# The order of the experts at the start of a vision tower's second mixture of experts, and its stores

## The chip, the core and the metric

The kernel runs on one core of a Trainium2 chip. The metric is the device time of one execution in microseconds (us), of which the median over several executions is taken. The engines are named as in the profile: PE (matrix products), PEld (its weight loads), DVE (vector engine), ACT (scalar engine, activations), POOL (GpSimd), SP (the engine that issues the DMAs; SPq is its sequencer). SBUF is the on-chip memory, PSUM the eight banks that PE writes its sums to.

## The reference

The whole program is a small vision tower of two layers on 16 images of 49 tokens (784 tokens of 256 features): patch embedding, attention, a mixture of 32 experts, attention again, and a second mixture of experts with 8 routed experts of width 128, of which each token takes 2, and one shared expert that every token takes. Only the second mixture is touched here. Its input is the normed stream, and its result is added to the stream `h`:

```python
scores = sigmoid(x @ router_weight.T)                      # 784 x 8
choice = scores + correction_bias
group_scores = top_k(choice.reshape(-1, 2, 4), 2)[0].sum(-1)
masked = where(best group only, choice, 0.0)
topk_idx = top_k(masked, 2)[1]
topk_w = take_along_axis(scores, topk_idx)
topk_w = topk_w / (topk_w.sum(-1, keepdims=True) + 1e-20)
comb = (one_hot(topk_idx, 8) * topk_w[..., None]).sum(1)    # 784 x 8, weights of the experts
g = einsum('th,ehi->tei', x, w_gate)
u = einsum('th,ehi->tei', x, w_up)
y = einsum('tei,eih->teh', silu(g) * u, w_down)
routed = einsum('teh,te->th', y, comb)
shared = (silu(x @ sw_gate) * (x @ sw_up)) @ sw_down
h = h + routed + shared
```

## The kernel before

The kernel is written by hand as one program for each engine. The order on an engine is the order in which the code stands, and engines meet at semaphores: `then_inc` raises one when an instruction has ended, `wait_ge` waits for a value. There is no scheduler.

The second mixture is dense: every expert is computed for all 784 tokens, in two halves `h` of 392 tokens (four of the eight tiles each). The expert's weights lie in two buffers that take turns (`w1_high`, `w1_low`, `buf` 0 and 1). Every product is made of three, of a high and a low part of each operand. For one expert and one half the work is one *half-step*:

- PE `gate_up(buf, h)` (L1761): 12 products of 392 columns into the PSUM banks 2h (gate) and 2h+1 (up).
- ACT `gate_silu` (L1311): the activation of the gate into `silu1[h]`.
- DVE, for a routed expert only (L1106): `silu1[h]` times the expert's weight for each token. Tokens lie along the columns here, so the weights have to be spread to all 128 partitions (`comb_b`, which lies in the tile `room`).
- DVE (L1084): times the up part, from PSUM. ACT `hidden_high` (L1308): the high part of it. DVE (L1086): the low part, which raises `hid1_ready`.
- PE `down(buf, h)` (L1771): 12 products of 256 columns, added to the sums in the PSUM banks 4 and 5 (h = 0) or 6 and 7 (h = 1). Tokens lie along the partitions here. All nine experts add to the same sums. ACT clears these banks ahead of the first (L1303), which PE waits for (`sums_cleared`).

POOL splits the weights of each expert into high and low parts (L1406, L1408). It waits for the loads, for the last `gate_up` that reads the buffer, and for the last `down` that does.

The shared expert is first, since it needs no weights from the router. While PE works on it, DVE makes the router's choice (L1034 to L1074). PE then turns `comb` (L1787), DVE copies it out of PSUM (L1096), SP stores it to DRAM (L615), and SP loads it back spread to all partitions, two experts in a transfer (`spread_weights`, L622). With these, the first routed expert's hidden rows are weighted. From then on PE runs `gate_up` and `down` of the halves in turn, in a loop of four passes of two experts each. At the end DVE waits for the last `down`, adds the four pairs of banks and stream tiles (L1112), and SP stores the output in two transfers (L636), one for each image of a pair.

Of the kernel before, what the change touches and what calls it, by code (L numbers as in the profile page):

```python
# [8 lines left out]
F32 = mybir.dt.float32  # L9
# [8 lines left out]
P = 128  # L18
# [94 lines left out]
def vit_tower(nc, dram, out):  # L113
    ctx = ExitStack()
    with ctx:
# [289 lines left out]
        sums_cleared = sem("sums_cleared")  # L405
# [43 lines left out]
        def _(sp):  # L449
# [182 lines left out]
            spread_weights(E1 // 2 - 1)  # L632
# [12 lines left out]
        def _(ve):  # L645
# [407 lines left out]
            steps.do(nc.vector.tensor_scalar(choice[:], choice[:], 0.0, None, ALU.add))  # L1053
            for t in range(TILES):
                steps.mark(nc.vector.max(sorted1[:, t, :], choice[:, t, :]))
            steps.wait()
            for t in range(TILES):
                steps.mark(nc.vector.max_index(index1[:, t, :], sorted1[:, t, :], choice[:, t, :]))
            steps.wait()
# [9 lines left out]
            steps.do(nc.vector.tensor_reduce(total1[:], weight1[:], AX.X, ALU.add))  # L1069
            steps.do(nc.vector.tensor_scalar(total1[:], total1[:], 1e-20, None, ALU.add))  # L1070
# [3 lines left out]
            nc.vector.tensor_tensor(comb1[:].rearrange("p e t -> p t e"), picks1[:, :, 0, :], picks1[:, :, 1, :],  # L1074
                                    ALU.add).then_inc(comb_ready, 1)


            def joined(h):
                return (x.rearrange("p (m q) -> p m q", q=S) for x in (silu1[h][:], psum[:, 2 * h + 1, 0:HALF]))

            def hidden_parts(n, h):

                hidden, up = joined(h)
                nc.vector.tensor_tensor(hidden, hidden, up, ALU.mult).then_inc(product1_ready, 1)  # L1084
                ve.wait_ge(high1_ready, n + 1)
# [773 lines left out]
```

## Time and profile before

| | |
|---|---|
| three executions | 559.58, 559.66 and 560.79 us, median 559.66 |
| the profiled execution | 563.59 us, of which the trace spans 561.80 |
| PE busy | 406.5 us (72% of the span) |
| PE weight loads | 353.3 us (63%) |
| DVE busy | 365.4 us (65%) |
| ACT busy | 251.9 us (45%) |
| POOL busy | 243.6 us (43%) |
| DMA | 82.85 MB, 147 GB/s on the mean |
| second mixture of experts, first product to end of span | 471.7 to 561.8 us |

The shares are means over stages with different limits. The part of the program that is touched is the last 90 us; its stretches are in the first group of rows below. Columns named "busy (x)" hold busy us and the number of instructions; PEclk is the granted clock of PE as a share of 2.4 GHz.

### The profile page before, as it was taken

Reading aid. Unit: us, or ns where it says so; the run is one execution under the profiler, and the core shown is the slowest. Engines: PE = TensorE matmul, PEld = TensorE weight load, DVE = VectorE, ACT = ScalarE, POOL = GpSimd, SP = SyncE. Lnnn points to the kernel's source line nnn. Section 1 sums busy time; section 2 is a strip of 40 time slices with the busy share of each in tenths; the row PEclk is TensorE's granted clock in tenths of the full one; section 3 lists DMA queues with packets and bytes.
Section 4 is the critical chain, followed back from the end, with each engine's and each line's share of the span. In section 5 each row is a group of like instructions: output and inputs, shape, how many; then the busy total and the mean of one; then the engine's idle time right before and its main releaser. Section 6 shows DMA issues by size and latency. Waiting matters only on the chain.

```text
span 561.8 us, 9849 instructions
## 1 busy us (share of the span) xinstructions
PE 406.5 (72%) x3221; PEld 353.3 (63%) x3221; DVE 365.4 (65%) x841; ACT 251.9 (45%) x491; POOL 243.6 (43%) x243
## 2 busy tenths in 40 slices
PE   5899989865279999999915554663763456679991
PEld 4778877644179999999902233432443335679991
DVE  5667777664689999999945666556654425444442
ACT  1245555444348888888700242524334435122220
POOL 0104666655534544455678872474301005234410
PEclk9999999785579999999967677756766765889997
DMA  8995111111358999999663685545424111133201
GB/s 291 407 400 198 66 60 58 57 51 59 98 164 278 303 313 316 320 321 316 220 187 100 121 127 79 111 82 88 96 41 55 16 14 57 59 97 115 102 0 57
DMA packets 102238, 82.85 MB, mean 147 GB/s; under 512 B 69406, under 2 KB 74942, under 8 KB 102078
## 3 DMA queue, kind: packets, MB, share of 16 engines
q1 hardware_dynamic: 96062, 69.58, 42.4%
q0 software_dynamic: 6144, 12.87, 7.5%
q8 instruction: 17, 0.28, 0.2%
q14 instruction: 15, 0.12, 0.1%
HBM read 56.40 MB, written 29.94 MB: 154 GB/s over the span
## 4 chain that ended last, share of the span: by engine, by line
PE 50%; DVE 18%; DMA 10%; issue 7%; POOL 5%; ACT 4%; SPq 4%; DVEq 0%; POOLq 0%; ACTq 0%
PE psum L1458 38%; PE psum L1777 4%; DVE H L928 3%; POOL room L1367 2%; POOL spare L1367 2%; PE psum L1600 2%; DMA qkv_flat<-work 2%; SPq L568 2%; DMA ctx_flat<-CX 1%; PE psum L1506 1%; SPq L577 1%; DMA room<-comb_flat 1%; PE psum L1469 1%; DMA room<-expert_results,used_slots 1%; DMA y_rows<-ctx_flat 1%
## 5 line engine op out<-in xcount | busy, mean ns | idle before, releaser
L1458 PE MATMUL psum<-N_high,w_high 128*128 128x256 f32 (+1 forms) x264 | 84.4, 320 | 4.1 <-DVE N_low L873 3.0
L1341 POOL DMA_INDIRECT expert_rows<-row,slots x64 | 63.4, 991 | 50.1 <-issue 27.3
L1348 POOL TENSOR_TENSOR w_low<-gu_w,w_high 128x768 fp32r<-128x768 f32 x30 | 55.6, 1853 | 61.9 <-ACT w_high L1165 61.9
L1458 PE MATMUL psum<-N_low,w_high 128*128 128x256 f32 (+1 forms) x264 | 81.5, 309 | 0.0
L1458 PE MATMUL psum<-N_high,w_low 128*128 128x256 f32 (+1 forms) x264 | 80.8, 306 | 0.0
L1367 POOL DMA_INDIRECT spare<-expert_results,used_slots x48 | 50.4, 1050 | 13.9 <-issue 13.3
L1458 PEld LDWEIGHTS psum<-N_high,w_high 128*128 128x128 f32 x264 | 52.5, 199 | 4.4 <-issue 4.4
L1458 PEld LDWEIGHTS psum<-N_low,w_high 128*128 128x128 f32 x264 | 52.6, 199 | 0.0
L1458 PEld LDWEIGHTS psum<-N_high,w_low 128*128 128x128 f32 x264 | 52.5, 199 | 0.0
L1123 ACT ACT_TABLE_LOAD x35 | 44.9, 1283 | 9.2 <-DMA tok_b<-in_tok_b 8.6
L1458 PE MATMUL psum<-wqkv,NT 128*128 128x512 f32 (+1 forms) x64 | 35.8, 723 | 0.9 <-ACT NT L1242 0.9
L1458 PE MATMUL psum<-dn_high,hid_high 128*128 128x256 f32 x128 | 35.2, 286 | 1.6 <-DVE dn_low L886 1.6
L1458 PE MATMUL psum<-dn_low,hid_high 128*128 128x256 f32 x128 | 34.8, 282 | 0.0
L1458 PEld LDWEIGHTS psum<-NT,spare 128*128 128x128 f32 x256 | 30.6, 197 | 1.4 <-ACT NT L1134 0.7
L928 DVE SCALAR_TENSOR_TENSOR H<-spare,weights,H 128x256 f32<-128x256 f32 x48 | 23.3, 485 | 12.3 <-DMA spare<-expert_results,used_slots 10.9
L1458 PE MATMUL psum<-NT,spare 128*128 128x98 f32 x256 | 30.7, 277 | 0.5 <-ACT NT L1134 0.5
L1458 PEld LDWEIGHTS psum<-wqkv,NT 128*128 128x128 f32 x64 | 17.1, 281 | 18.4 <-issue 16.1
L1165 ACT CAST w_high<-gu_w 128x768 fp32r<-128x768 f32 x32 | 26.6, 834 | 3.7 <-DMA gu_w<-in_gu_w 2.6
L1458 PE MATMUL psum<-room,QK 32*64 32x98 f32 x256 | 7.7, 378 | 27.5 <-ACT QK L1246 27.5
L1406 POOL CAST w_high<-gu_w 128x512 fp32r<-128x512 f32 (+1 forms) x18 | 9.4, 523 | 40.4 <-PE psum L1777 30.9
L1600 PE MATMUL psum<-const,xrows 128*128 128x128 f32 x128 | 20.2, 282 | 9.0 <-DMA xrows<-expert_rows 9.0
L1389 POOL TENSOR_TENSOR residual<-N,bo 128x256 f32<-128x256 f32 x8 | 6.0, 748 | 47.0 <-DVEq L985 47.0
(217 smaller groups left out, 1077.4 us busy)
## 6 DMA issues: line engine op xcount, KB each, us to landing
gu_w<-in_gu_w SPq DMA_DIRECT2D x32, 384.0 KB, 4.2
expert_rows<-zeros SPq DMA_DIRECT2D x2, 4096.0 KB, 23.1
dn_w<-in_dn_w SPq DMA_DIRECT2D x32, 256.0 KB, 3.4
xrows<-expert_rows SPq DMA_DIRECT2D x32, 256.0 KB, 3.7
expert_results<-y_rows SPq DMA_DIRECT2D x32, 256.0 KB, 3.6
gu_w<-in_w SPq DMA_DIRECT2D x9, 384.0 KB, 3.1
room<-comb_flat SPq DMA_DIRECT2D x4, 784.0 KB, 5.7
qkv_flat<-work SPq DMA_DIRECT2D x8, 384.0 KB, 2.7
```

The lines of the kernel that those rows point to most:

```text
L568: sp.dma_start(QK_rows[t % 2][SLOT * im:SLOT * im + SLOT, n, :].rearrange("q (h d) -> q h d", d=HD), head_rows(t, im, n)).then_inc(qk_load ...
L928: ins = nc.vector.scalar_tensor_tensor(stream, gathered_rows[t % 3][:, k, :], weights[:, t, k:k + 1], stream, ALU.mult, ALU.add)
L1123: nc.scalar.activation(table_of[:, n:n + 1], cols("eps"), function)
L1165: nc.scalar.copy(gu_high[u][:], gu_w[u][:].rearrange("p k n -> p (k n)")).then_inc(gu_high_ready, 1)
L1341: pool.indirect_dma_start(table, bass.IndirectOffsetOnAxis(ap=slots[:, t, k:k + 1], axis=0), row[t % 2][:], None, bounds_check=E0 * ROWS - ...
L1348: nc.gpsimd.tensor_tensor(gu_low[u][:], gu_w[u][:].rearrange("p k n -> p (k n)"), gu_high[u][:].bitcast(F32), ALU.subtract).then_inc(gu_lo ...
L1367: pool.indirect_dma_start(gathered_rows[t % 3][:, k, :], None, results[0:rows, :], bass.IndirectOffsetOnAxis(ap=used_slots[:, t, k:k + 1], ...
L1389: nc.gpsimd.tensor_tensor(residual[t % 3][:], N[t % 2][:], bo1[:], ALU.add)
L1406: nc.gpsimd.tensor_copy(high, w1[u][:, lo:hi]).then_inc(high_step, 1)
L1458: mm = nc.tensor.matmul(dst, a, b, start=(n == 0), stop=(n == len(terms) - 1))
L1600: mm = nc.tensor.transpose(bank(u, 0)[:, f * CAP + c * P:f * CAP + (c + 1) * P], xrows[u][:, c, f * P:(f + 1) * P], cols("ident"))
L1777: mm = nc.tensor.matmul(psum[:, 4 + at // 2, (at % 2) * D:(at % 2 + 1) * D], a, b, start=False, stop=True, skip_group_check=True)
```

## The change

Expert order: routed expert 0 is now the first, the shared one the second, and routed experts 1 to 7 follow. The hidden rows of expert 0 are not weighted. Its sums are alone in the PSUM banks, and DVE adds them to the stream with the weight as a scalar of each partition, which `comb1` holds before it is turned (`add_first_expert`). The shared expert and the rest then start new sums in the same banks. The banks are no longer cleared by ACT: the first product into each bank starts it anew.

Router: DVE's work on the hidden rows of expert 0 stands between the steps of the choice. The sum of the two weights and the 1e-20 are one instruction where they were two. The first two experts' stages and the third's first stages are written out, and the loops have three passes instead of four. The first transfer of spread weights holds one expert instead of two.

End: the adds of half 0 wait only for the `down` of half 0, and the output is stored in three parts, of 4, 2 and 2 tiles, with two transfers each.

```diff
@@ SP
-            def spread_weights(n):
+            def spread_weights(first, experts):
-                at = bass.ds(n * (2 * TOKENS), 2 * TOKENS)
+                at = bass.ds(first * TOKENS, experts * TOKENS)
...
-            spread_weights(0)
+            spread_weights(1, 1)
             with sp.Fori(0, (E1 - 4) // 2) as i:
                 sp.wait_ge(comb_loaded, i * 16 + 16)
-                spread_weights(i + 1)
+                spread_weights(i * 2 + 2, 2)
...
-            sp.wait_ge(final_ready, TILES // 2)
-            for im in range(2):
-                sp.dma_start(out.rearrange("(t i) q f -> i q t f", i=2)[im],
-                             H[SLOT * im:SLOT * im + S, :, :]).then_inc(out_stored, 16)
-            sp.wait_ge(out_stored, 32)
+            for pairs, lo, hi in ((2, 0, 4), (3, 4, 6), (4, 6, 8)):
+                sp.wait_ge(final_ready, pairs)
+                for im in range(2):
+                    sp.dma_start(out.rearrange("(t i) q f -> i q t f", i=2)[im, :, lo:hi, :],
+                                 H[SLOT * im:SLOT * im + S, lo:hi, :]).then_inc(out_stored, 16)
+            sp.wait_ge(out_stored, 96)
@@ DVE
+            def weighted_hidden(n, h, w):
+                ve.wait_ge(silu1_ready, n + 1)
+                steps.do(nc.vector.tensor_tensor(silu1[h][:], silu1[h][:], w, ALU.mult))
+                hidden_product(n, h)
+                hidden_low(n, h)
+
+            def add_first_expert(h):
+                ve.wait_ge(down1_done, h + 1)
+                for t in range(HT * h, HT * (h + 1)):
+                    ins = nc.vector.scalar_tensor_tensor(H[:, t, :], psum[:, 4 + t // 2, (t % 2) * D:(t % 2 + 1) * D],
+                                                         comb1[:, 0, t:t + 1], H[:, t, :], ALU.mult, ALU.add)
+                ins.then_inc(first_added, 1)
...
-            steps.do(nc.vector.tensor_reduce(total1[:], weight1[:], AX.X, ALU.add))
-            steps.do(nc.vector.tensor_scalar(total1[:], total1[:], 1e-20, None, ALU.add))
+            ve.wait_ge(silu1_ready, 2)
+            hidden_product(1, 1)
+            steps.do(nc.vector.scalar_tensor_tensor(total1[:], weight1[:, :, 0], 1e-20, weight1[:, :, 1], ALU.add, ALU.add))
...
+            ve.sem_inc(comb_ready, 1)
             ve.wait_ge(comb_turned, 1)
-            nc.vector.tensor_copy(comb_T[:], psum[0:E1 * TILES, 0, 0:P]).then_inc(comb_copied, 1)
-            shared_hidden(1)
+            nc.vector.tensor_copy(comb_T[:], psum[0:E1 * TILES, 2, 0:P]).then_inc(comb_copied, 1)
+            for h in range(2):
+                add_first_expert(h)
+                ve.wait_ge(silu1_ready, h + 3)
+                hidden_product(h + 2, h)
+                hidden_low(h + 2, h)
+            ve.wait_ge(comb_loaded, 16)
+            for h in range(2):
+                weighted_hidden(h + 4, h, comb_b[:, TOKENS + h * HALF:TOKENS + (h + 1) * HALF])
...
-            ve.wait_ge(down1_done, 2 * (E1 + 1))
             for b in range(TILES // 2):
+                ve.wait_ge(down1_done, 2 * (E1 + 1) - (1 if b < TILES // 4 else 0))
@@ ACT
-            for b in range(4, 8):
-                ins = nc.scalar.copy(psum[:, b, :], zeros[:, 0:psum.shape[2]])
-            ins.then_inc(sums_cleared, 1)
@@ PE
             gate_up(0, 0)
             gate_up(0, 1)
             pe.wait_ge(hid1_ready, 1)
+            down(0, 0, alone=True)
+            pe.wait_ge(down1_split, 2)
+            gate_up(1, 0)
+            pe.wait_ge(hid1_ready, 2)
             pe.wait_ge(comb_ready, 1)
-            nc.tensor.transpose(psum[0:E1 * TILES, 0, 0:P], comb1[:].rearrange("p e t -> p (e t)"), cols("ident")
+            nc.tensor.transpose(psum[0:E1 * TILES, 2, 0:P], comb1[:].rearrange("p e t -> p (e t)"), cols("ident")
                                 ).then_inc(comb_turned, 1)
-            pe.wait_ge(sums_cleared, 1)
+            down(0, 1, alone=True)
+            pe.wait_ge(comb_copied, 1)
+            gate_up(1, 1)
+            pe.wait_ge(hid1_ready, 3)
+            pe.wait_ge(first_added, 1)
+            down(1, 0, alone=True)
+            pe.wait_ge(down1_split, 3)
+            gate_up(0, 0)
+            pe.wait_ge(hid1_ready, 4)
+            pe.wait_ge(first_added, 2)
+            down(1, 1, alone=True)
+            gate_up(0, 1)
+            pe.wait_ge(hid1_ready, 5)
             down(0, 0)
-            pe.wait_ge(comb_copied, 1)
-            with pe.Fori(0, E1 // 2) as i:
+            with pe.Fori(0, E1 // 2 - 1) as i:
```

On DVE, from the search for the eight largest values of each token to the first half's low part. `silu10` and `silu11` are `silu1` of the halves 0 and 1, likewise `hid1_low0`. Before:

```order
L1055 MAX sorted1<-choice 128x8 x8
L1058 MAX_INDEX index1<-sorted1,choice 128x8 x8
L1060 CAST index1f<-index1 128x16
L1064 TENSOR_TENSOR picks1<-const,index1f 128x128
L1066 TENSOR_TENSOR picked1<-picks1,sig1 128x128
L1068 TENSOR_REDUCE weight1<-picked1 128x16
L1069 TENSOR_REDUCE total1<-weight1 128x8
L1070 TENSOR_SCALAR total1<-total1 128x8
```

Now, from the same place on:

```order
L1086 MAX sorted1<-choice 128x8 x8
L1061 TENSOR_TENSOR silu10<-silu10,psum 128x392
L1091 MAX_INDEX index1<-sorted1,choice 128x8 x8
L1067 TENSOR_TENSOR hid1_low0<-silu10,hid1_high0 128x8x49
L1094 CAST index1f<-index1 128x16
L1098 TENSOR_TENSOR picks1<-const,index1f 128x128
L1100 TENSOR_TENSOR picked1<-picks1,sig1 128x128
L1102 TENSOR_REDUCE weight1<-picked1 128x16
L1061 TENSOR_TENSOR silu11<-silu11,psum 128x392
L1105 SCALAR_TENSOR_TENSOR total1<-weight1 128x8
```

The first half's two instructions on hidden rows stood behind the whole choice and now stand inside it; the second half's product does too.

On PE, at the end of the first expert's `gate_up` of half 1, with the semaphores that are waited for. Before:

```order
L1458 MATMUL psum<-N3_low,w1_high0 128x392
L1458 MATMUL psum<-N3_high,w1_low0 128x392
L1787 MATMUL psum<-const,comb1 64x128 [waits comb_ready,hidden1_ready]
L1777 MATMUL psum<-w1_high0,hid1_high0 128x256 [waits sums_cleared]
L1777 MATMUL psum<-w1_low0,hid1_high0 128x256
L1777 MATMUL psum<-w1_high0,hid1_low0 128x256
```

Now:

```order
L1483 MATMUL psum<-N3_low,w1_high0 128x392
L1483 MATMUL psum<-N3_high,w1_low0 128x392
L1802 MATMUL psum<-w1_high0,hid1_high0 128x256 [waits hidden1_ready]
L1802 MATMUL psum<-w1_low0,hid1_high0 128x256
L1802 MATMUL psum<-w1_high0,hid1_low0 128x256
```

The first `down` no longer stands behind the turning of `comb1`; 24 products (that `down` and the second expert's first `gate_up`) stand ahead of it now.

## Rows read from the trace of the kernel before

**Rows 1.** Busy time, granted clock and DMA by stretch (windows view).
```profile
core 0: us, PE busy (x) PEld busy (x) DVE busy (x) ACT busy (x) POOL busy (x), PEclk, DMA share, GB/s
471.70:478.40 6.70, 6.65 (x24) 6.33 (x24) 5.63 (x38) 4.46 (x8) 2.76 (x4) 0.65 0.23 70
478.40:483.30 4.90, 0.00 (x0) 0.00 (x0) 4.02 (x11) 0.92 (x2) 1.98 (x2) 0.99 0.00 0
483.30:486.60 3.30, 3.26 (x15) 3.26 (x16) 1.32 (x3) 0.53 (x1) 0.00 (x0) 0.50 0.04 8
...
492.20:495.40 3.20, 0.00 (x1) 0.00 (x0) 1.71 (x4) 0.92 (x2) 2.24 (x2) 1.00 0.46 139
...
496.80:500.30 3.50, 3.50 (x14) 3.50 (x13) 0.57 (x1) 0.31 (x1) 0.00 (x0) 0.51 0.20 82
500.30:546.80 46.50, 46.50 (x316) 46.28 (x316) 22.98 (x39) 13.39 (x26) 17.55 (x22) 1.00 0.21 68
546.80:551.80 5.00, 3.23 (x25) 2.82 (x24) 1.72 (x4) 1.03 (x2) 0.00 (x0) 1.00 0.00 0
```

**Rows 2.** Chain of waits from the router to the loop: start us, us, what.
```profile
476.73 1.20 DVE index L1058 x9
...
486.55 6.21 DMA room<-comb_flat
...
504.35 1.40 PE psum L1777 x12
...
507.90 1.40 PE psum L1777 x12
```

**Rows 3.** Timeline around the choice: start us, us, engine, line, operation, [idle before].
```profile
478.02 0.34 PE L1458 MATMUL psum<-N_high,w_low 128*128 128x392 f32 x1
...
479.33 1.26 POOL L1408 TENSOR_TENSOR w_low<-gu_w,w_high 128x512 fp32r<-128x512 f32 x1
479.34 1.28 DVE L1070 TENSOR_SCALAR total<-total 128x8 f32<-128x8 f32 x1
...
481.42 0.27 DVE L1074 TENSOR_TENSOR comb<-picks 128x64 f32<-128x64 f32 x1
...
483.34 0.42 PE L1787 MATMUL psum<-const,comb 128*64 128x128 f32 x1 [4.98 <-DVE hid_low L1086]
...
483.80 0.28 DVE L1096 COPY comb_T<-psum 64x128 f32<-64x128 f32 x1 [0.52 <-PE psum L1787]
```

**Rows 4.** Timeline of the last stage and the end.
```profile
546.79 0.28 PE L1777 MATMUL psum<-w_high,hid_high 128*128 128x256 f32 x1
...
546.99 0.50 ACT L1313 ACTIVATE silu<-psum 128x392 f32<-128x392 f32 x1 [1.14 <-PE psum L1458]
...
548.23 0.56 DVE L1084 TENSOR_TENSOR silu<-silu,psum 128x392 f32<-128x392 f32 x1
...
549.44 0.57 DVE L1086 TENSOR_TENSOR hid_low<-silu,hid_high 128x392 fp32r<-128x392 f32 x1 [0.65 <-ACT hid_high L1308]
550.06 0.38 PE L1777 MATMUL psum<-w_high,hid_high 128*128 128x256 f32 x1 [1.71 <-DVE hid_low L1086]
...
551.78 2.48 DVE L1112 TENSOR_TENSOR H<-psum,H 128x512 f32<-128x512 f32 x4 [1.77 <-PE psum L1777]
554.29 0.81 SPq L636 DMA_DIRECT2D out<-H  x2
```

**Rows 5.** Timeline: nearest DVE operations to the new adds.
```profile
455.91 0.48 DVE L994 SCALAR_TENSOR_TENSOR H<-Z,rstd_z,H 128x256 f32<-128x256 f32 x1
...
463.26 0.42 DVE L983 TENSOR_TENSOR Z<-psum,residual 128x256 f32<-128x256 f32 x1 [4.99 <-PE psum L1458]
```

**Rows 6.** Line L622's spread weights, from issue to landing.
```profile
DMA to landing us min/median/max: 4.3/5.7/6.2
```

**Rows 7.** Windows view while the output is stored, columns as in Rows 1.
```profile
556.00:558.00 2.00, 0.00 (x0) 0.00 (x0) 0.00 (x0) 0.00 (x0) 0.00 (x0) 0.50 0.45 136
558.00:560.00 2.00, 0.00 (x0) 0.00 (x0) 0.00 (x0) 0.00 (x0) 0.00 (x0) 0.50 0.47 161
```

More of the change, by code:

```diff
@@ L1073, in _ @@
             steps.do(nc.vector.tensor_tensor(flat, flat, repeat(weight1[:].rearrange("p t k -> p (t k)"), E1), ALU.mult))
[L1074 to L1085, printed above, removed]
-                nc.vector.tensor_tensor(hid1_low[h][:].rearrange("p t i q -> p (t i) q")[:, :, 0:S], hidden,
-                                        hid1_high[h][:].rearrange("p t i q -> p (t i) q")[:, :, 0:S].bitcast(F32),
-                                        ALU.subtract).then_inc(hid1_ready, 1)
@@ L1090, in shared_hidden @@
-            def shared_hidden(h):
-                ve.wait_ge(silu1_ready, h + 1)
-                hidden_parts(h, h)
-            shared_hidden(0)
-            ve.wait_ge(comb_turned, 1)
-            nc.vector.tensor_copy(comb_T[:], psum[0:E1 * TILES, 0, 0:P]).then_inc(comb_copied, 1)
-            shared_hidden(1)
-            with ve.Fori(0, E1 // 2) as i:
+            steps.mark(nc.vector.tensor_tensor(comb1[:].rearrange("p e t -> p t e"), picks1[:, :, 0, :], picks1[:, :, 1, :],
+                                               ALU.add))
@@ new lines, in _ @@
+            hidden_low(1, 1)
+            steps.wait()
+            ve.sem_inc(comb_ready, 1)
+            ve.wait_ge(comb_turned, 1)
+            nc.vector.tensor_copy(comb_T[:], psum[0:E1 * TILES, 2, 0:P]).then_inc(comb_copied, 1)
[7 more added lines that the diff above has]
+                weighted_hidden(h + 4, h, comb_b[:, TOKENS + h * HALF:TOKENS + (h + 1) * HALF])
@@ L1099, in _ @@
+            with ve.Fori(0, E1 // 2 - 1) as i:
                 steps.begin(i, 4)
-                ve.wait_ge(comb_loaded, i * 16 + 16)
+                ve.wait_ge(comb_loaded, i * 16 + 32)
                 for j in range(2):
                     for h in range(2):
-                        n = i * 4 + (2 + 2 * j + h)
-                        ve.wait_ge(silu1_ready, n + 1)
-                        w = comb_b[:, bass.ds(i * (2 * TOKENS) + (j * TOKENS + h * HALF), HALF)]
-                        steps.do(nc.vector.tensor_tensor(silu1[h][:], silu1[h][:], w, ALU.mult))
-                        hidden_parts(n, h)
@@ L1317, in _ @@
                 hidden_high(h, h)
-            with act.Fori(0, E1 // 2) as i:
+            for e in range(1, 3):
+                for h in range(2):
+                    later_hidden(2 * e + h, h)
+            with act.Fori(0, E1 // 2 - 1) as i:
                 for j in range(2):
                     for h in range(2):
-                        n = i * 4 + (2 + 2 * j + h)
-                        act.wait_ge(hid1_ready, n - 1)
-                        gate_silu(n, h)
-                        act.wait_ge(down1_done, n - 1)
-                        hidden_high(n, h)
+                        later_hidden(i * 4 + (6 + 2 * j + h), h)
         @block.gpsimd
@@ L1769, in gate_up, with down @@
                 mm.then_inc(gu1_ready, 1)
-            def down(buf, h):
+            def down(buf, h, alone=False):
                 w_high, w_low = (x[buf][:, KD * 2 * I1:NW] for x in (w1_high, w1_low))
```

43 lines of the change are left out of this document (33 added, 10 removed).

## The prediction, made before the changed kernel was run

> **What bounds the kernel now.** I read the windows view of the last 90 us first. PE is busy throughout 500.3 to 546.8 at a granted clock of 1.00, its upper level of 2.4 GHz, with DVE busy 22.98 of 46.5 us: the loop is bound by PE [rows 1]. Nothing in the change makes a product cheaper, so a gain can only come from the ends of this stage. There PE stands still from 478.4 to 483.3 and from 492.2 to 495.4, and it runs at the lower level (0.50 and 0.51, 1.2 GHz) from 483.3 to 486.6 and from 496.8 to 500.3, each time after one of these gaps [rows 1].
>
> The chain of waits names what fills the gaps. The first is the router's choice: PE is done with both halves of `gate_up` at 478.36, the choice ends at 481.69, and the first `down` and the transpose stand behind it [rows 3]. The second is the round trip of the weights through DRAM: `comb_T` is copied by 484.08, the spreading starts at 486.55 and lands 6.21 later [rows 2, 3]. In the loop one half-step takes 507.90 - 504.35 = 3.55: 1.40 for `down` and so 2.15 for `gate_up` [rows 2]. At the end come a gap of 1.71, the last `down`, 2.48 us of adds and the store [rows 4].
>
> **The first stages, step by step, on the clock of the trace.** I walk the new order with the old durations.
>
> - The search for the maxima ends at 476.71, just ahead of the row at 476.73 [rows 2]. The product on hidden rows (0.56, [rows 4]) goes in: 477.3. The index search takes 1.20 [rows 2]: 478.5. The low part, 0.57 [rows 4]: 479.1. PE had finished at 478.36 [rows 3], so its first gap shrinks to 0.8, and `down` starts at 479.15 instead of 483.4. ACT's high part lies beside the index search. The 2.1 us of clearing on ACT that are gone lay beside PE's slow first `gate_up` and were worth nothing.
> - PE: `down` to 480.55, `gate_up` of the shared expert's half 0 to 482.7.
> - DVE: a price stands in the old row that depends on POOL. The addition of 1e-20 to 8 elements took 1.28, started 0.01 after POOL's split of 1.26 and ended with it [rows 3]. POOL starts this split when PE leaves `gate_up`, which doesn't move, so at 479.33 another small DVE instruction is caught (the comparison that makes `picks1`) until about 480.6. From there six small steps of 0.2 to 0.3, the second half's product (0.56) and its low part (0.57) lead to 483.7, where `comb_ready` is raised. Without the stall it would be 482.7. I take 483.7, as the row of the stall is there. The second gap is then 1.05.
> - The transpose starts at 483.75, 0.41 later than the 483.34 of before [rows 3]. `comb_T` is ready at 484.5. PE goes on with `down` of half 1 (485.25) and the shared `gate_up` of half 1 (487.4).
> - New on DVE: 4 adds of expert 0's sums for each half, 128x256, one source in PSUM and a scalar for each partition. No row shows this form. Nearest are the same operation from SBUF at 0.48 and a plain add from PSUM at 0.42 [rows 5]; from above, four adds of 512 columns took 2.48 [rows 4]; from below, pipelined adds of 0.36 each would make 1.45. I take 4 x 0.48 = 1.92, the row of the same operation. Then product, ACT's high part and low part, from 548.23 to 550.01 = 1.78 [rows 4]. Together 3.70 for each half against PE's 3.55: for two half-steps DVE sets the pace, barely. 484.5 + 3.70 = 488.2; PE's third gap is 0.85. Next 491.9; PE's `gate_up` ended at 491.8; fourth gap 0.15, fourth `down` at 491.95.
> - The weights of routed expert 1 are first wanted when the activation after 491.8 ends (0.50, [rows 4]), at 492.35. The spreading starts 2.47 after the copy, as before (484.08 to 486.55), so at 486.95, and has landed by 493.15 even at 6.2, the longest of the four old ones of double the size [rows 6]. The half's chain would then end at 495.5, just when PE has finished `gate_up` of half 1. So the round trip is covered on both counts, and `down` five starts at 495.5.
> - From there on 12 half-steps of 3.55 = 42.6 lead to the seventeenth `down` at 538.1; it started at 546.79 [rows 4]. **First term: 8.7 us.** It consists of some 5.3 us of gaps and two slow stretches (3.3 and 3.5 us at half the rate, worth about 1.65 each) [rows 1]. That PE keeps its upper level across gaps of 1.05 and less is drawn from the gap of 1.71 with the stretch at 1.00 around it [rows 1, 4].
>
> Queues that the steps pass: SP's next weight load (expert 4 of the new count) stands behind the first spreading and is issued some 2 us earlier than before; POOL needs it at 495.5 for a product at 503.9. POOL's split of the third expert waits for `down` two, which now ends at 485.25, and its 1.2 us of work end 3 us ahead of PE's need. The spreading of the next two experts, issued by 493.2, lands by 499.4 at the longest, which is when it is wanted. That is the thinnest cover in the chain; uncovered it costs at most some 0.5.
>
> Bounds of this term: without DVE's stall the whole chain is up to 0.9 better; adds at 0.36 give up to 0.9, adds at 0.62 (2.48 for four) cost 2 x 0.54 = 1.1; a fall of the clock costs 1.65. So 5.9 to 10.5.
>
> The GPSIMD Engine Reference of the Trainium skill (Specifications) says that the vector engine and GpSimd contend when a vector instruction has two SBUF inputs or runs in a two-port mode. The row of 1.28 beside POOL's 1.26 agrees. By that rule the new adds, with one input in PSUM, pass POOL's splits unharmed; if they were caught as well, one half would come 1.2 later and the term would be 7.5.
>
> **The end.** The last `down` starts at 541.35, the low part just before it. Two adds of half 0 (0.62 each, [rows 4]) now lie beside this `down`, so the first store is issued at +1.25 after its start instead of 554.29 - 550.06 = +4.23: 2.98 earlier. The two stores of before took 561.80 - 554.29 = 7.51, in which 0.80 MB moved at 136 to 161 GB/s, about 5.5 us, with a DMA share of only 0.45 to 0.47 [rows 4, 7]. The new parts follow at +2.35 and +3.2, each pair with 0.81 of issue, so all is queued by +4.0, long before the first half has drained. If the drain sets the end, it comes 3.0 earlier. **Second term: 3.0 us**, bounded below by 1.0 (the last pair takes the full 7.51 from its issue at +3.2) and above by 5 (the drain runs twice as fast, and the last issue decides).
>
> The Trainium skill, DMA: Bandwidth & Descriptors (Why a DMA increments its semaphore by 16 and not by 1), says that a transfer uses the largest count up to 16 that divides its outermost dimension, on the lowest-numbered engines. An outermost 49 gives seven of 16, 0.44; the shares of 0.45 and 0.47 agree. By it all six parts queue on the same seven, and the term stays 3.0; six parts spread over all engines would make it nearly 5.
>
> **The sum.** 8.7 + 3.0 = 11.7 us. The profiled execution of before took 563.59, 3.93 over the median of 559.66; after the change a profiled one would take 551.9 and the median is **548.0 us**.
>
> **Rivals.**
> - The wait moves to DVE. Adds at 0.62, caught once by POOL, or the second spreading late: each half-step in front of the loop ends 0.5 to 1.2 later, and one fall of the clock may follow (1.65). Term one is 5.5 to 7.5, the time 549 to 552. For it: DVE has 3.70 of work to PE's 3.55 by my own sum. Against it: it lasts two half-steps only.
> - The stores use more engines at once when more are queued. For it: the share of 0.45. Against it: two were queued before and did not go beyond it. Time 546.
> - Slower than before: PE stays at the lower level. The four gaps lie within 16 us, and before the change a gap of 3.2 brought the clock down after work had begun again [rows 1]. Should gaps of about 1 do it too, the four `down` and four `gate_up` from 479.15 on take 14.2 us more, less the 2.1 us of gaps that they fill, and the rise after the loop has begun takes about as long as at 471.7 (4.6 us at the lower level, 2.3 lost). 548.0 + 12.1 + 2.3 = 562.4. It decides only if the clock falls by 483 and doesn't rise again up to 495; the fifth gap, 1.71 with no fall, speaks against it.
>
> **How the numbers follow.** Forecast 0.68 (own range 546.5 to 549.3), the wait on DVE 0.18, faster stores 0.08, the clock 0.03; 0.03 for what I don't see. The range for 8 in 10 takes in the unstalled chain below and most of the DVE case above: 545.4 to 551.2. A measurement of this kernel tells about 0.2%, 1.1 us, from no change. Faster 0.94, same 0.02, slower 0.04.
>
> **What would show it.** The first `down` starts 0.8 after the last `gate_up` product of half 1, not 5. PE has four gaps before the loop, none over 1.3, and a granted clock of 1.00 from 480 to the last `down`. The new adds last 0.42 to 0.50. Half-steps of the loop are 3.55 as before. From the last `down`'s start to the span's end it is 8.7 instead of 11.7. DMA share of the stores stays near 0.45. I am wrong if the clock row shows 0.50 after 483, if a DVE instruction other than one small one is stretched by POOL, or if the last stores land more than 5 us after their issue.

## The result, and the profile after

The changed kernel took 552.97 us, the median of four executions (552.39 to 554.10); the kernel before 560.14 (559.58 to 560.79). The ratio is 0.9874, with a 95% interval of 0.9853 to 0.9896. So the change is faster, as forecast, but by 7.2 us where I had forecast 11.7, and 552.97 lies 1.8 above the range of 545.4 to 551.2. The ratio forecast with it, 548.0 / 559.66, was 0.979.

Four executions of each turned out to be few: the four of the kernel before spread over 1.2 us, where 89 spread over 11.4, so the interval above is too narrow. Two later samples, `a_again` and `a3`, gave the ratios 0.982 (0.977 to 0.987) and 0.981 (0.977 to 0.984), or 10.3 and 10.4 us on their means; for `a3` I had expected 9 to 10.5 and a ratio of 0.981 to 0.984. Over all of them, 89 executions of the kernel before have a mean of 561.67 and spread from 555.5 to 566.9, and 16 of the changed kernel have a mean of 551.88 and spread from 550.0 to 554.1. The effect by these means is **9.8 us, with an uncertainty of 0.8**. One execution at 723 us, with a granted clock of 0.55 where the others have 0.82 to 0.84, is left out, and without the others that count as slow, more than 1.5% above the fastest of their kernel, the effect is 9.5. The changed kernel also scatters half as much: the standard deviation fell from 2.4 to 1.2 us.

The first stages in the windows view of the changed kernel, which answer to [rows 1]. The columns are the stretch, its length, busy us of PE, of its weight loads, of DVE, ACT and POOL with their counts, PE's granted clock, the DMA share and GB/s:

```profile
476.90:479.50 2.60, 2.59 (x15) 2.26 (x13) 2.50 (x26) 1.03 (x2) 0.00 (x0) 0.99 0.46 151
479.50:480.70 1.20, 0.00 (x0) 0.00 (x0) 1.20 (x7) 0.50 (x1) 0.96 (x2) 1.00 0.00 0
480.70:484.50 3.80, 3.76 (x24) 3.47 (x24) 3.53 (x11) 0.53 (x1) 1.13 (x1) 1.00 0.01 2
484.50:485.10 0.60, 0.07 (x2) 0.03 (x2) 0.52 (x2) 0.46 (x1) 0.00 (x0) 1.00 0.00 0
485.10:543.80 58.70, 56.88 (x385) 55.94 (x385) 31.41 (x57) 15.97 (x32) 20.57 (x26) 1.00 0.25 82
545.00:550.00 5.00, 0.00 (x0) 0.00 (x0) 0.11 (x1) 0.00 (x0) 0.00 (x0) 0.86 0.43 133
```

PE's two gaps of 4.9 and 3.2 us have become 1.2 and 0.6, and its clock is at 1.00, the upper level, from there to the last product: no slow stretch is left. The last row is the store, whose DMA share of 0.43 is close to that of before [rows 7].

The timeline of the same kernel at the places of my walk (start us, us, engine, line, operation, in brackets the idle time before it):

```profile
479.76 0.93 DVE L1067 TENSOR_TENSOR hid_low<-silu,hid_high 128x392 fp32r<-128x392 f32 x1
480.35 1.48 POOL L1433 TENSOR_TENSOR w_low<-gu_w,w_high 128x512 fp32r<-128x512 f32 x1
480.61 1.25 DVE L1094 CAST index1f<-index 128x16 f32<-128x16 uint32 x1
480.74 0.38 PE L1802 MATMUL psum<-w_high,hid_high 128*128 128x256 f32 x1 [1.26 <-DVE hid_low L1067]
485.08 0.30 PE L1816 MATMUL psum<-const,comb 128*64 128x128 f32 x1 [0.53 <-DVE hid_low L1067]
485.62 1.64 DVE L1081 SCALAR_TENSOR_TENSOR H<-psum,comb,H 128x256 f32<-128x256 f32 x4
492.67 0.28 PE L1802 MATMUL psum<-w_high,hid_high 128*128 128x256 f32 x1
538.84 0.28 PE L1802 MATMUL psum<-w_high,hid_high 128*128 128x256 f32 x1
542.11 0.38 PE L1802 MATMUL psum<-w_high,hid_high 128*128 128x256 f32 x1 [1.71 <-DVE hid_low L1067]
543.28 4.52 SPq L637 DMA_DIRECT2D out<-H  x6
```

The router's first DVE instruction starts at 473.98 here, against 472.39 before; nothing ahead of it was changed, and over the traces of both kernels it started anywhere from 469.6 to 475.2. So I count from it. The fourth `down` (492.67) comes after 18.7 us where it took 28.3, the seventeenth (538.84) after 64.9 where it took 546.79 - 472.39 = 74.4. From the seventeenth `down` to the end of the span it is 12.6, where it was 15.0. In these two traces the change is worth 9.5 + 2.4 = 11.9, where my sum says 11.7. The clocked executions say less. That contradiction is what the experiments had to settle.

### The profile page after: what moved, and what is told of

Its sections match the earlier page's. It is cut to its first block, busy times and chain, and to the rows that moved or that the text cites. A ratio compares the mean times of both kernels' runs of the same rounds, so it can differ in the third digit from the quotient of the medians.

```text
span 551.5 us, 9832 instructions
## 1 busy us (share of the span) xinstructions
PE 405.7 (74%) x3221; PEld 351.3 (64%) x3221; DVE 368.0 (67%) x846; ACT 251.1 (46%) x487; POOL 243.5 (44%) x243
## 4 chain that ended last, share of the span: by engine, by line
PE 46%; DVE 20%; DMA 10%; issue 8%; POOL 5%; SPq 5%; ACT 4%; DVEq 0%; POOLq 0%; ACTq 0%
PE psum L1483 34%; PE psum L1802 4%; DVE H L929 3%; POOL room L1392 2%; POOL spare L1392 2%; PE psum L1625 2%; DMA qkv_flat<-work 2%; DMA ctx_flat<-CX 2%; SPq L568 2%; DMA gate_w<-in_gate_w 1%; PE psum L1531 1%; SPq L577 1%; DVE y_rows L869 1%; DMA spare<-expert_results,used_slots 1%; DMA y_rows<-ctx_flat 1%
## 5 line engine op out<-in xcount | busy, mean ns | idle before, releaser
L1392 POOL DMA_INDIRECT spare<-expert_results,used_slots x48 | 50.4, 1050 | 13.9 <-issue 12.5
L1483 PE MATMUL psum<-wqkv,NT 128*128 128x512 f32 (+1 forms) x64 | 38.5, 771 | 0.9 <-ACT NT L1265 0.9
L1483 PEld LDWEIGHTS psum<-dn_high,hid_high 128*128 128x128 f32 x128 | 24.5, 192 | 2.0 <-DVE dn_low L887 1.8
```

Source lines behind the costliest of these rows:

```text
L1392: pool.indirect_dma_start(gathered_rows[t % 3][:, k, :], None, results[0:rows, :], bass.IndirectOffsetOnAxis(ap=used_slots[:, t, k:k + 1], ...
L1483: mm = nc.tensor.matmul(dst, a, b, start=(n == 0), stop=(n == len(terms) - 1))
```

## The experiments

A stage length below is always "router's first DVE instruction to the start of the seventeenth `down`", and an end "from there to the end of the span". Differences to the kernel before are between means over all executions, with the 95% uncertainty in brackets; ratios are those of the run's own comparison, with their interval.

**The same kernels again.** Edits: none.

> The kernel before, unchanged, as a second sample of its profile. Measured so far: the change took 7.2 us off the median (560.14 to 552.97), while inside the traced stage, from the router's first DVE instruction to the end of the span, 89.4 us became 77.5, 11.9 less, as the sum said. Theory A (the stage of before is shorter in an ordinary execution than in the one profiled): here the time from that instruction to the end is 84 to 86 us. Theory B (the stage is 89.4 again, and the changed kernel loses 4 to 5 us ahead of it): the time is 89 to 90 and the router starts at 468 to 470. Theory C (only the profiled execution of before was unusual ahead of the stage, and everything scatters by some us): start and length both scatter, and the timed ratio is 1.000 with an interval of 0.003.

> The changed kernel, unchanged, as a second sample of its profile. Theory A: router's first instruction at 468 to 474, from it to the end 77 to 78 again, ratio 0.987. Theory B: the router starts at 473 to 475 again, 4 to 5 later than in the kernel before. Theory C: ratio nearer to 0.979, the first measurement being a chance.

Measured: the kernel before 561.55 us against 561.39 for its twin (ratio 0.997, 0.993 to 1.001), its executions between 555.5 and 565.1; the changed kernel 551.66. The stage of before was 74.97 long and its end 15.0; of after 63.97 and 12.45. Between these two traces the saving is 13.5, even more than 11.9, and between the clocked executions of this sample 10.3. Theory B fell: the router started at 472.9 and 474.2. The scatter of theory C was there. Theory A's 84 to 86 us from the router to the end didn't come either, it was 90.0; but both profiled executions of the kernel before lay 2 to 3 us above its mean, so the theory itself was not excluded.

**The two parts alone.** `tail_only` is the kernel before with the diff's parts on the adds and the stores; `order_only` is the changed kernel without them.

> The kernel before with the end alone: adds of half 0 beside the last down, and the output stored in three parts. By my sum 3.0 us off, ratio 0.9946; from the start of the last down to the end of the span 8.8 instead of 11.7. In the changed kernel's trace it was 9.4, so 2.3 off and 0.9958 if the issue of six transfers (4.5 us there) costs the rest. Rival: the stores gain nothing but the two adds, 1.2 us, 0.998.

> The changed kernel with the old end: all adds after the last down, two transfers. By my first term 8.7 us off the kernel before, ratio 0.9845; the trace of the changed kernel showed 9.5 from the router's first instruction to the seventeenth down, 0.983. If the loss of 4 to 5 us against the sum lies in this part (theory A or B), ratio 0.991.

Measured: `tail_only` 2.9 (1.3) faster, ratio 0.995 (0.991 to 0.999), end 12.5 instead of 15.0. `order_only` 8.5 (1.4) faster, ratio 0.985 (0.980 to 0.990), stage 64.80. The sum of both is 11.4, 9.8 within their uncertainty. The surprise stood elsewhere: in `tail_only`, whose code up to the seventeenth `down` is word for word that of the kernel before, the stage took 71.05, not 74.4.

**Three more profiles of the kernel before.** Edits: none.

> The kernel before, unchanged, for its profile. 59 timed executions of it so far spread from 555.5 to 566.9 with a mean of 561.7; the change takes 9.5 with an uncertainty of 1.0 off the mean, while the traces give 11.4. The code up to the seventeenth down took 71.05, 74.40 and 74.97 from the router's first instruction in three traces. Theory 1 (the stage has a short and a long form, and ordinary executions are mostly short): two or all of three more profiles show 71 to 72. Theory 2 (it is long, and what is missing lies ahead of the stage): 74 to 75 in all, and the router starts at 469 to 471 on the mean.

> As the run before it: another profile of the kernel before, unchanged. Short form 71 to 72 (the clock falls once at most before the fourth down, the weights land within 4.2 of their issue), long form 74 to 75 (landing after 5.5 or more, and the clock falls a second time after the gap).

> As the run before it: another profile of the kernel before, unchanged, with the same two forms expected.

Measured: 71.48, 70.62 and 71.24. All six traces of this code together:

| trace | first spread weights, issue to landing | third `down`, after the router's start | PE's second gap | stage | time of this execution |
|---|---|---|---|---|---|
| first profile of before | 6.21 | 23.1 | 3.2 | 74.40 | 563.59 |
| `b_again` | 5.50 | 23.7 | 2.6 | 74.97 | 564.65 |
| `b3` | 4.45 | 21.7 | 0.7 | 71.48 | 560.84 |
| `b5` | 4.35 | 21.5 | 0.4 | 71.24 | 560.06 |
| `tail_only` | 4.11 | 21.2 | 0.2 | 71.05 | 560.47, with the new end |
| `b4` | 4.04 | 20.8 | 1.3 | 70.62 | 557.00 |

The stage of before has **a long and a short form**, and the one profile that I had was of the long one. The windows view of `b5`, the short form, to be read against [rows 1]:

```profile
482.00:486.20 4.20, 3.10 (x14) 3.10 (x15) 1.89 (x4) 1.36 (x3) 0.00 (x0) 0.50 0.03 6
486.20:489.50 3.30, 3.30 (x15) 3.30 (x15) 0.00 (x0) 0.09 (x1) 0.00 (x0) 0.66 0.65 227
...
491.00:493.40 2.40, 1.97 (x12) 1.65 (x10) 1.61 (x3) 0.98 (x2) 1.78 (x3) 1.00 0.66 196
493.40:497.00 3.60, 3.60 (x25) 3.60 (x26) 1.71 (x3) 0.58 (x2) 1.85 (x2) 1.00 0.52 202
```

Its chain of waits has the transfer of the first spread weights (start us, us, what):

```profile
486.32 4.35 DMA room<-comb_flat
```

The waits view of PE there shows what is left of the second gap (who waited for whom, us in total, times, longest):

```profile
PE psum L1787 <- DVE hid_low L1086: 5.7, 1, 5.7
PE psum L1777 <- DVE hid_low L1086: 0.4, 1, 0.4
```

The weights land 1.9 us sooner than in [rows 2], PE works at the lower level for longer and is only just done when they are there, the gap of 3.2 is 0.4, and the clock doesn't fall a second time. In both forms the third `down` waits for the weights; what parts them is how late it comes. In the long form it is 1.4 to 2.9 us later than in the short one. Then the second fall of the clock adds 1.5: from the third to the fourth `down` it takes 5.2 and 5.1 us, where the short form takes 3.7.

A late landing is one way to this, and not the only one. In `b_again` it was late by 1.1 to 1.5, and the low part behind it took 1.63 instead of 0.57, beside a split on POOL. Two lines of its timeline:

```profile
494.90 1.63 DVE L1086 TENSOR_TENSOR hid_low<-silu,hid_high 128x392 fp32r<-128x392 f32 x1 [0.65 <-ACT hid_high L1308]
494.85 1.26 POOL L1408 TENSOR_TENSOR w_low<-gu_w,w_high 128x512 fp32r<-128x512 f32 x1
```

The landing itself can be followed in the windows view, first in the first profile of before, cut at 3.5 us from the issue, then the same in `b5`:

```profile
486.55:490.05 3.50, 3.50 (x25) 3.50 (x24) 0.00 (x0) 0.50 (x1) 0.00 (x0) 0.99 0.68 218
490.05:492.76 2.71, 2.15 (x12) 1.82 (x11) 0.00 (x0) 0.00 (x0) 1.52 (x3) 1.00 0.05 21
486.32:489.82 3.50, 3.50 (x18) 3.50 (x17) 0.00 (x0) 0.41 (x1) 0.00 (x0) 0.69 0.65 229
489.82:490.67 0.85, 0.85 (x10) 0.85 (x9) 0.00 (x0) 0.09 (x1) 0.00 (x0) 1.00 0.06 22
```

For 3.5 us both run alike, at 218 and 229 GB/s. What comes behind runs at a share of 0.05 and 0.06, which is one of 16 DMA engines, and lasts 2.7 us in the one and 0.85 in the other. So the late landing is not a slower transfer but a last few packets on a single engine.

**Keeping PE busy in the first gap.** The kernel before, with 20 products into PSUM bank 7, which ACT then clears:

```diff
+            product(psum[:, 7, 0:HALF], [(N3_high[:, 1, 0:P], N3_high[:, 0, 0:HALF])] * 20).then_inc(kept_busy, 1)
             pe.wait_ge(hid1_ready, 1)
@@ ACT
+                if h == 0:
+                    act.wait_ge(kept_busy, 1)
+                    nc.scalar.copy(psum[:, 7, :], zeros[:, 0:psum.shape[2]]).then_inc(sums_cleared, 1)
```

> The kernel before, with 20 products of 392 columns after the first expert's gate_up, whose sums are cleared before use, so that PE isn't idle while DVE makes the choice. Nothing else changes, and ACT's high part may come up to 0.5 later. Theory 1 (my sum: the slow stretch after the first gap costs 1.65): the clock stays at 1.00 and the fifth down comes 1.65 earlier. Rival (the first slow stretch lies beside the round trip of the weights and costs nothing): the second gap grows by as much, the third down starts at 21 to 24 after the router's first instruction as in the three traces of this order (21.24, 23.06, 23.70), and the time is that of the kernel before within the scatter.

Its windows view:

```profile
477.90:482.00 4.10, 3.76 (x22) 3.43 (x20) 3.71 (x10) 0.30 (x1) 2.00 (x2) 1.00 0.01 2
483.40:487.00 3.60, 3.60 (x25) 3.60 (x26) 1.32 (x3) 0.53 (x1) 0.00 (x0) 1.00 0.06 12
490.90:495.30 4.40, 0.08 (x1) 0.08 (x1) 2.67 (x4) 0.92 (x2) 1.87 (x2) 0.76 0.57 186
495.30:501.00 5.70, 5.70 (x24) 5.70 (x25) 1.49 (x3) 0.53 (x1) 0.00 (x0) 0.59 0.18 72
```

The clock stays at 1.00 after the first gap, where it was 0.50, and PE is done with its work earlier. The time doesn't follow: the second gap is 4.4 us although the weights landed after 3.97, and the clock falls after it. The kernel is 2.1 (1.3) slower, ratio 1.005 (1.001 to 1.008), stage 75.05. The rival is right: the first slow stretch of the kernel before cost nothing. PE's slow work filled the time of the round trip.

The gap of 4.4 is not PE's earlier end alone, though. The third `down` came at 23.1, in the short form at 20.8 to 21.7. Two steps of the round trip were longer, as the timeline shows:

```profile
484.05 1.18 SPq L616 DMA_DIRECT2D comb_flat<-comb_T  x2
487.74 4.53 SPq L623 DMA_DIRECT2D room<-comb_flat  x2
491.67 1.26 POOL L1411 TENSOR_TENSOR w_low<-gu_w,w_high 128x512 fp32r<-128x512 f32 x1
491.95 1.40 DVE L1107 TENSOR_TENSOR silu<-silu,room 128x392 f32<-128x392 f32 x1 [6.30 <-DMA room<-comb_flat]
```

From the first store of the weights to their spreading it took 3.69 us, where all six traces of before have 2.44, and the weighting of the hidden rows took 1.40 instead of 0.57, beside the split that POOL starts when PE leaves `gate_up`, here earlier. So the slowing by 2.1 is measured, and the fall of the clock behind the gap is seen, but how much of the gap comes from PE's earlier end alone this one trace doesn't tell.

**Which half of the new start carries the gain.** `choice_first` has the new order of experts, but DVE makes the whole choice before it touches hidden rows; `interleave_only` has the interleaving, but the shared expert first:

```diff
@@ choice_first, DVE: moved behind the last step of the choice
-            ve.wait_ge(silu1_ready, 1)
-            hidden_product(0, 0)
...
@@ interleave_only, DVE
-            for h in range(2):
-                add_first_expert(h)
-                ve.wait_ge(silu1_ready, h + 3)
-                hidden_product(h + 2, h)
-                hidden_low(h + 2, h)
             ve.wait_ge(comb_loaded, 16)
             for h in range(2):
+                weighted_hidden(h + 2, h, comb_b[:, h * HALF:(h + 1) * HALF])
```

> The changed kernel with the interleaving alone undone: DVE makes the whole choice, then the hidden rows of expert 0. In the changed kernel the first down starts 6.76 us after the router's first DVE instruction, in three traces of it with a scatter of 0.4, and the seventeenth at 64.0 to 64.9. Theory 1 (the new order of the experts does the work, the interleaving only a part): comb_ready is raised about 1.2 earlier, the first down starts at about 11.0, PE stands still for 5 us and the clock falls once, fifth down about 3 to 4 later than in the changed kernel. Rival (the round trip of the weights sets the pace anyway, and its start comes earlier here): less than 1 us later.

> The changed kernel with the order of the experts alone undone: the shared expert first, routed expert 0 second and weighted like the rest, ACT clears the sums; the interleaved choice, the first down ahead of the transpose, and the new end stay. Theory 1 (neither half of the new start brings anything alone, as the run with the choice first showed 71.2 to the seventeenth down, the short form of the kernel before): the first down comes at 6.8, but the weights' round trip, 2.5 and 4.2 after the copy at 11.8, holds the third down until 20.8, PE stands still for 5 to 6 us, and the seventeenth down is at 71 to 73. Rival (the interleaving is what gains, whichever expert is first): 65 to 67.

The windows view of `choice_first`, first the gap and then what follows:

```profile
478.70:483.80 5.10, 0.00 (x0) 0.00 (x0) 4.27 (x11) 0.91 (x2) 1.74 (x2) 0.88 0.01 2
483.80:488.00 4.20, 4.09 (x17) 4.09 (x18) 1.10 (x3) 0.53 (x1) 0.00 (x0) 0.50 0.00 0
490.00:494.00 4.00, 3.94 (x28) 3.55 (x25) 2.98 (x8) 1.03 (x2) 1.14 (x2) 1.00 0.04 6
```

And of `interleave_only`:

```profile
479.00:484.50 5.50, 4.47 (x29) 3.82 (x28) 5.15 (x17) 1.52 (x3) 1.90 (x2) 1.00 0.01 1
488.30:494.50 6.20, 0.02 (x1) 0.00 (x0) 1.68 (x4) 0.92 (x2) 1.87 (x2) 0.77 0.56 190
494.50:499.50 5.00, 4.93 (x22) 4.93 (x23) 1.62 (x4) 0.53 (x1) 0.00 (x0) 0.61 0.43 164
```

`choice_first`: first `down` after 11.0, a gap of 5 us and the slow stretch as before, no second gap, stage 71.19; 4.5 (1.2) faster than before, of which the end accounts for 2.9. `interleave_only`: first `down` after 6.4, but a gap of 6.2 at the third and a slow stretch there, stage 72.73; 1.8 (1.1) faster, all of it from the end. With both, the stage is 64.0 to 64.9. So neither half gains more than some 1.6 alone, which is not told from nothing (1.8), and together they gain 7 (9.8 less 2.9) to 8.5 (`order_only`). Each removes one of two waits. What the interleaving saves at the first goes into waiting at the second. The new order alone takes away a second wait that the short form hides behind PE's slow work anyway: its stage is that of the short form, 71.1. In `choice_first` I had expected the fifth `down` 3 to 4 us later than in the changed kernel; it was 28.3 - 22.2 = 6.1 later.

**POOL against the choice.** In the changed kernel, POOL's wait for one more semaphore:

```diff
                 if before:
                     pool.wait_ge(gu1_ready, n * 2 - 2)
+                    pool.wait_ge(comb_ready, 1)
```

> The changed kernel, POOL's split of the third expert's gate and up weights held back until comb_ready, so that it can't meet the router's steps on DVE. In the changed kernel's trace a low part took 0.93 instead of 0.57 and a cast of 16 elements 1.25 instead of 0.17 beside it. Theory 1 (the two engines get in each other's way): both rows fall to 0.57 and 0.17, the transpose comes 1.4 earlier, PE's first two gaps shrink from 1.8 to about 0.9, fifth down 0.7 to 0.9 earlier, ratio 0.0015 lower than the changed kernel's. Rival (the long rows have another cause): they stay.

The two instructions in its timeline, and behind them POOL's split and the new adds:

```profile
477.89 0.55 DVE L1067 TENSOR_TENSOR hid_low<-silu,hid_high 128x392 fp32r<-128x392 f32 x1
478.35 0.17 DVE L1094 CAST index1f<-index 128x16 f32<-128x16 uint32 x1
482.23 1.30 POOL L1433 TENSOR_TENSOR w_low<-gu_w,w_high 128x512 fp32r<-128x512 f32 x1
482.68 1.64 DVE L1081 SCALAR_TENSOR_TENSOR H<-psum,comb,H 128x256 f32<-128x256 f32 x4
```

0.93 became 0.55 and 1.25 became 0.17, and the wait ahead of the transpose is gone. The split now comes later and lies beside the new adds: they last 1.64, as without it, so the split doesn't hold up adds with an input in PSUM. Without the edit the long rows go where POOL's work goes: in `a_again` the split started 0.9 us later than in the first trace, counted from the router's start, and there the low part and the cast took 0.55 and 0.17 too, while two later steps were long (0.58 instead of 0.29 and 0.42 instead of 0.16). The fifth `down` came at 21.18, where three traces of the changed kernel have 21.34, 22.20 and 22.25. The time is 0.9 lower than the changed kernel's with an uncertainty of 1.5: the mechanism is shown, its worth is not told from nothing by the clocked executions.

**Stores on all DMA engines.** In the changed kernel, SP's six transfers take 48 of the 49 rows, and two from ACT's queue the last row of each image:

```diff
-                    sp.dma_start(out.rearrange("(t i) q f -> i q t f", i=2)[im, :, lo:hi, :],
-                                 H[SLOT * im:SLOT * im + S, lo:hi, :]).then_inc(out_stored, 16)
+                    sp.dma_start(out.rearrange("(t i) q f -> i q t f", i=2)[im, 0:S - 1, lo:hi, :],
+                                 H[SLOT * im:SLOT * im + S - 1, lo:hi, :]).then_inc(out_stored, 16)
@@ ACT
+            act.wait_ge(final_ready, 4)
+            for im in range(2):
+                act.dma_start(out.rearrange("(t i) q f -> i q t f", i=2)[im, S - 1:S, :, :],
+                              H[SLOT * im + S - 1:SLOT * im + S, :, :]).then_inc(out_stored, 16)
```

> The changed kernel with 48 of the 49 token rows in SP's six transfers and the last row of both images in two more from ACT's queue. Theory 1 (a transfer uses the largest count of DMA engines up to 16 that divides its outermost dimension: 48 gives 16, 49 gives 7): DMA share 0.9 or more while it drains, and the end is set by the last issue: from the last down's start to the end 7 instead of 9.2, 2.2 us off. Rival (the rate is bound by the 1 KB pieces or by DRAM, not by the number of engines): share below 0.6 and no more than 0.5 us off.

The windows view of its fullest microsecond, and then of the whole drain, from the first to the last packet, in `store48`, the changed kernel and the kernel before:

```profile
543.00:544.00 1.00, 0.00 (x0) 0.00 (x0) 0.43 (x1) 0.00 (x0) 0.00 (x0) 1.00 0.91 240
542.45:546.35 3.90, 0.00 (x0) 0.00 (x0) 0.98 (x2) 0.00 (x0) 0.00 (x0) 1.00 0.75 206
544.10:550.75 6.65, 0.00 (x0) 0.00 (x0) 1.01 (x2) 0.00 (x0) 0.00 (x0) 0.84 0.40 121
555.10:561.10 6.00, 0.00 (x0) 0.00 (x0) 0.00 (x0) 0.00 (x0) 0.00 (x0) 0.50 0.42 134
```

At its fullest the share is 0.91 and the rate 240 GB/s. Over the whole drain it is 0.75 and 206, where the changed kernel has 0.40 and 121; my 0.9 or more came in one microsecond only. The end is 10.0 against 12.5 on the mean of three, 2.5 less, and the time 2.2 (1.6) less (549.69 against 551.88). The shares fit seven of sixteen engines (0.44) for 49 rows and all of them for 48, and no other run tried a third row count.

**A version that beats both.** `pool_late` and `store48` together, with the first image of each pair stored from SP's queue and the second from ACT's:

> The changed kernel with POOL's split held back until comb_ready, and with the stores of 48 rows and one row, those of the first image of each pair from SP's queue and of the second from ACT's. From the single runs: 0.9 off in the first stages and 2.6 in the end, 0.5 more by issuing from two queues: from the last down's start to the end of the span 6.2 instead of 9.3; mean time 548 where the changed kernel has 552.2, ratio 0.975. Rival (the two queues' issues slow each other, or the one-row transfers end last): the end is 7 or more and the time 549 or more.

Measured: 548.24 median, mean 547.82, 13.9 (1.0) faster than before, ratio 0.974 (0.971 to 0.977), and 4.1 faster than the changed kernel. Stage 64.17, end 9.8 instead of the expected 9.5 (6.2 from the last `down`): issuing from two queues brought only 0.2 of the 0.5 that I had put down for it.

## Why the prediction was right and wrong

**The bound, the two gaps and their cover: right.** PE bound the loop before and after, its first gap became 1.26 (forecast 0.8), the second 0.53 (forecast 1.05), and the clock stayed at 1.00 from 480 to the last `down`. The third, forecast as 0.85, was 0.1 (PE is busy 3.82 of the 3.91 us ahead of the third `down`), and the fourth was none. The seventeenth `down` came 64.9 after the router's start, in four traces 64.0 to 64.9; my walk has 538.1 - 472.39 = 65.7. The walk through the new order is the part that held best.

**POOL's stall: right in kind, too small.** I let it catch one small instruction, and named any other as a sign of being wrong. That sign came: it caught the low part as well (0.93), and in other traces of the changed kernel it fell on `picked1` (0.58 and 1.27). It lies in the path and moves by some tenths with each execution.

**The new adds: right one by one, too long in the sum.** 0.47 each against 0.48; but four of them take 1.64, not 1.92, since with no wait between them one starts 0.39 after the other. That is why the third gap is small and the fourth is gone. The lower bound of 0.36 each stood on no row.

**The weights' trip: right.** It was covered in every trace of the new order, at a landing of 3.5 to 3.6.

**The first term of 8.7 was mis-sized, and this is the step that failed.** The new side of the difference was right within 1.1 (65.7 against 64.6 on the mean of four traces). The old side, 546.79 as one trace had it, was the long form of a stage that takes 70.6 to 71.5 in four of six traces. Against the short form the change is worth 71.1 - 64.6 = 6.5, against the long one 10.1. By the clocked means the term is 9.8 - 2.5 = 7.3; `order_only` alone gave 8.5 (1.4), which would not exclude 8.7. I had the two causes in front of me: the landing of 6.2 was the longest of four, whose shortest is 4.3 [rows 6], and the two falls of the clock. Those four are four different transfers of one execution, so they said nothing of how the first one scatters. I used them to test the new order and did not ask what the old order does with a shorter landing. That 11.7 met the 11.9 of the two traces was in part luck: both lean on the same long execution, and the new side was 0.8 too long.

**"Two slow stretches, worth about 1.65 each": half wrong.** The first was worth nothing: without it, in `kept_busy`, the kernel was no faster; in the short form PE's slow work fills most of the time up to the landing. Only the second, of the long form, costs, 1.5.

**The second term of 3.0 measured 2.5.** The first store is issued 1.17 after the last `down`'s start, as I had it (1.25). But the six transfers need 4.52 us of issue, so the last is queued at +5.7 and not at +4.0, and they drain in 6.6 us where the two of before took 6.0 (121 against 134 GB/s in the rows above). So the end of the span comes 8.2 after the first issue and not 7.5. From the last `down` to the end it is 9.4, not 8.7. No trace shows why the rate is lower. The count of engines was right, and the bound that six parts might use more of them fell away.

**The conversion to the median failed too.** I wrote that the profiled execution stood 3.93 above the median, and kept that distance for the changed kernel. It is no cost of profiling: the changed kernel's profiled execution is 553.29 with a median of 552.97. Of the 3.93, 1.9 are its distance from the mean of 89 executions (561.67), and the long form, 3.6 above the short one, is enough for that. The other 2.0 are the distance of my three executions' median, 559.66, from the same mean. 563.59 - 11.7 = 551.9 for "a profiled one" was nearly right, but only since that one had the long form; 548.0 for the median was not.

**What makes up the 5.0 between 548.0 and 552.97.** The effect is 9.8 and not 11.7, which is 1.9. The median of before that I started from lay 2.0 below the mean, and the four executions after the change lay 1.1 above theirs. The mis-sized effect alone would have left the median at 559.66 - 9.8 = 549.9, inside my range; the other two took it out. Both fit chance in samples of three and four at standard deviations of 2.4 and 1.2, but that it was chance is not shown.

**How often the long form comes.** By the 9.8, between the 9.0 of the short form and the 12.6 of the long one, about a quarter of the ordinary executions have it. That share is worked out, not counted, and the uncertainty of 0.8 lets it be anything from none to 0.45; two of six traces had it.

**Rivals.** The wait on DVE came in no trace of the changed kernel: 1.64 + 1.78 is less than PE's 3.55. It would have given 549 to 552 and so almost the right time, for a wrong reason. Faster stores didn't come by themselves; `store48` had to ask for them. PE at the lower level did not come either.

**Left open.** Why the last packets of the first transfer of spread weights, those later than 3.5 us, take 0.5 to 1.0 us in some executions and 2.0 to 2.7 in others wasn't tried. Neither was why the store ahead of it takes longer in some kernels: from its first issue to the spreading it is 2.44 us in the six traces of before, 2.43 in `choice_first`, and 2.6 to 3.7 in the nine others. And the part of the scatter that lies ahead of the router, 469.6 to 475.2, is no part of this change.

## What to carry to other kernels

Before a saving is read out of one profile, ask which of the old waits in it depend on something that varies (a DMA's landing, a fall of the clock), and work the old side out at both ends as well as the new one; where the profiled execution stands above the median, part of what you mean to save may be that distance. Two waits in a row with work in between should be looked at together: here each removed alone gained at most 1.6 of some 7. A row count that 16 divides is worth a split of the last transfer.

## What the runs showed of the hardware

- A slow PE can be free and a fast one dear: with the first slow stretch gone the kernel was 2.1 us slower. A gap of 4.4 stood behind it, and after it the clock fell to the lower level.
- In these traces the clock was at the lower level after PE's gaps of 2.6 to 6.2 us and stayed at the upper one across those of 1.7 and less.
- The same transfer of weights, 784 KB, in the same code took 4.0 to 6.2 us to land. The difference is in its last packets, at a DMA share of 0.05 to 0.06, one of 16 engines.
- A DVE cast of 16 elements took 1.25 us beside a POOL subtraction and 0.17 away from it; POOL's own went from 1.48 to 1.30. Four adds with one input in PSUM took 1.64 with the subtraction and without it.
- Stores of 49 rows drained at a DMA share of 0.40 and 121 GB/s, stores of 48 rows at 0.75 and 206, at the fullest at 0.91 and 240. The Trainium skill, DMA: Bandwidth & Descriptors (Why a DMA increments its semaphore by 16 and not by 1), has the transfer use the largest count of engines up to 16 that divides its outermost dimension, which is seven for 49 rows and sixteen for 48. The traces agree.
